# A software-pipelined attention and tree-FFN kernel: slots taken in twos, another engine for one DMA, and new job times

**Profile.** How to read it: one execution, slowest core, us unless ns; L and a number is a source line. 1 busy time by engine, 2 the same in 40 slices (tenths; PEclk the granted TensorE clock), 3 DMA queues, 4 the chain that set the end, 5 groups by cost and what they waited for, 6 DMA issues and landing times.

```text
span 546.3 us, 23649 instructions
## 1 busy us (share of the span) xinstructions
PE 477.5 (87%) x9075; PEld 322.5 (59%) x9075; DVE 418.0 (77%) x1468; ACT 435.0 (80%) x1226; POOL 180.5 (33%) x402
## 2 busy tenths in 40 slices
PE   1457789999999999999999999999999999998963
PEld 1334555666666666666666666666666666666653
DVE  4247677889888888888888988888888888886351
ACT  1322688888898998888888899998888888887863
POOL 6100012233333333333333333333233333233262
PEclk9986899999999999999999999999999999999995
DMA  2033343333333333333333333333333333220001
GB/s 67 29 108 102 100 121 106 89 105 96 104 109 98 93 102 104 107 107 102 101 96 102 103 105 110 89 94 110 97 111 104 91 110 104 87 66 14 13 10 29
DMA packets 59585, 49.10 MB, mean 90 GB/s; under 512 B 11090, under 2 KB 53330, under 8 KB 59474
## 3 DMA queue, kind: packets, MB, share of 16 engines
q1 hardware_dynamic: 53138, 46.81, 28.8%
q10 hardware_dynamic: 6336, 0.79, 0.9%
HBM read 30.02 MB, written 16.78 MB: 86 GB/s over the span
## 4 chain that ended last, share of the span: by engine, by line
DVE 38%; PE 20%; issue 19%; ACT 13%; ACTq 3%; DMA 3%; SPq 2%; POOL 2%; DVEq 0%; POOLq 0%
DVE mx L730 6%; DVE mx L737 5%; PE misc L780 5%; PE smax L780 5%; ACT u L571 4%; DVE tree L672 4%; DVE tree L668 3%; DVE rest L691 3%; ACT xn L485 3%; DVE mx L725 3%; ACT probs L600 3%; ACTq L529 3%; DVE mx L733 2%; PE pvps L780 2%; PE sexp L780 2%
## 5 line engine op out<-in xcount | busy, mean ns | idle before, releaser
L600 ACT ACTIVATE probs<-sexp 128x512 f32<-128x512 f32 x320 | 192.8, 605 | 12.3 <-PE sexp L780 11.7
L780 PE MATMUL smax<-kd,qs 48*64 48x256 bf16 (+3 forms) x2048 | 127.3, 234 | 0.0
L780 PE MATMUL sexp<-qs,kd 51*64 51x256 bf16 (+3 forms) x2048 | 124.5, 231 | 0.0
L780 PE MATMUL smax<-mask,identb 64*64 64x256 bf16 (+1 forms) x640 | 89.4, 276 | 15.6 <-DMA qs<-spill 4.9
L780 PE MATMUL pvps<-probs,vaug 128*32 128x256 f32 (+3 forms) x2048 | 96.1, 305 | 0.0
L725 DVE TENSOR_REDUCE mx<-smax 128x2 f32<-128x512 f32 x128 | 85.5, 668 | 9.4 <-PE smax L780 9.2
L397 POOL TENSOR_TENSOR rstd<-vare,neghalf 128x2 f32<-128x2 f32 x128 | 88.9, 695 | 10.0
L780 PE MATMUL sexp<-identb,mask 64*64 64x256 bf16 (+1 forms) x640 | 88.1, 272 | 1.3 <-ACT probs L600 0.7
L780 PEld LDWEIGHTS smax<-kd,qs 48*64 48x64 bf16 x2048 | 87.6, 109 | 0.4
L780 PEld LDWEIGHTS sexp<-qs,kd 51*64 51x64 bf16 x2048 | 85.8, 107 | 0.0
L730 DVE TENSOR_REDUCE mx<-smax 128x2 f32<-128x384 f32 x128 | 70.5, 550 | 16.4 <-PE smax L780 16.3
(11 more groups left out here) (106 smaller groups left out, 1019.9 us busy)
## 6 DMA issues: line engine op xcount, KB each, us to landing
spill<-parts SPq DMA_DIRECT2D x32, 384.0 KB, 2.8
kd<-spill SPq DMA_DIRECT2D x64, 96.0 KB
qs<-spill SPq DMA_DIRECT2D x64, 96.0 KB
xin<-in_L_attn_x_dram SPq DMA_DIRECT2D x32, 128.0 KB, 2.6
kd<-spill SPq DMA_DIRECT2D x64, 64.0 KB
qs<-spill SPq DMA_DIRECT2D x64, 64.0 KB
out_dram<-outb SPq DMA_DIRECT2D x32, 128.0 KB, 1.9
kd<-spill SPq DMA_DIRECT2D x64, 32.0 KB
```

Source lines behind the costliest of these rows:

```text
L600: nc.scalar.activation(probs[b.two][:, n, :], sexp[n % 2][:, :], ACT.Exp, scale=float(DK) ** -0.5).then_inc(exp_done, 1)
L780: return nc.tensor.matmul(dst, lhsT, rhs, start=start, stop=stop, skip_group_check=True)
```

**Starting point.**

| what | value |
|---|---|
| median of 3 runs | 550.56 us (548.48 to 551.21) |
| the profiled execution | 548.13 us, its span 546.3 us |
| busy share of the span | TensorE 87%, VectorE 77%, ScalarE 80%, GpSimd 33% |
| chain of waits, share of the span | VectorE 38%, TensorE 20%, issue 19%, ScalarE 13%, ScalarE's DMA issues 3% |
| loop iterations | 40: 32 batches and 8 to drain |

**Task.**

```python
def attn(x, w_qkv, w_o):
    Q, K, V = einsum('bsm,qhkm->qbhsk', x, w_qkv)
    scores = einsum('bhsk,bhtk->bhst', Q, K) / sqrt(d_k)
    probs = softmax(where(causal, scores, -inf))
    return einsum('bsd,md->bsm', heads_joined(probs @ V), w_o)

def ffn(x, Wq, routers, leaf_keys, leaf_values, Wout_w, Wout_b):
    gate = sigmoid((x @ Wq.T) @ routers.T)          # 255 gates for a row
    lp = ones(rows, 256)
    for level in range(8):                          # product of branch probabilities
        lp = lp * branch(gate, level)
    return (lp @ leaf_values) @ Wout_w.T + Wout_b

x = x + layernorm(attn(layernorm(x), w_qkv, w_o))
x = x + layernorm(ffn(layernorm(x), Wq, routers, leaf_keys, leaf_values, Wout_w, Wout_b))
```

**Change tried.**

- TensorE, VectorE and ScalarE go through the slots in twos: first the jobs of both slots, then the units of both (and, on TensorE, the products with V after them). The order of the jobs within a pair of slots is written anew on ScalarE and VectorE, with the exponentials and the maxima last or nearly last.
- The two DMAs that put the rows of maxima into `qs` are issued by SyncE, between the spill and the stack, instead of ScalarE.
- The input of a batch is loaded a step ahead; the first one and the weights before the loop.
- All times are set anew. GpSimd has times of its own (T_RSTD). The levels of the tree are grouped in another way. The last time is 90 instead of 98, so that the loop has 39 iterations.

The diff, cut to its core:

```diff
-T_LOAD = 0
-T_LN1_STATS, T_LN1_NORM = 4, 7
-J_XT = 9
-J_QK, T_QK_REST, T_QK_MID, T_QK_LOW, T_SPILL, T_STACK = 11, 12, 13, 14, 16, 19
-J_V = 27
-T_MAX = 28
-T_MSPLIT = 38
-J_M, T_MROWS = 41, 42
-T_EXP = 46
-T_PV = (50, 53, 56, 59)
-T_ORAW = 60
+T_LOAD = -4
+T_LN1_STATS, T_RSTD1, T_LN1_NORM = 2, 3, 8
+J_XT = 10
+J_QK, T_QK_REST, T_QK_MID, T_QK_LOW, T_SPILL, T_STACK = 15, 16, 16, 18, 19, 22
+J_V = 19
+T_MAX = 30
+T_MSPLIT = 40
+J_M, T_MROWS = 44, 45
+T_EXP = 48
+T_PV = (52, 54, 58, 60)
+T_ORAW = 62
 J_O = 64
-J_OT, J_Y = 66, 68
-T_LN2_STATS, T_LN2_NORM, T_X1 = 68, 70, 69
-T_LN3_STATS = 71
-J_X1T, J_Z = 72, 79
-T_TREE = 79
-J_LPT, J_RET = 86, 94
-T_LN4_STATS, T_LN4_NORM, T_OUT, T_STORE = 94, 96, 96, 98
+J_OT, J_Y = 66, 69
+T_RSTD2, T_LN2_NORM, T_X1 = 69, 70, 71
+T_LN3_STATS, T_RSTD3 = 72, 73
+J_X1T, J_Z = 74, 77
+T_TREE = (76, 76, 78, 78, 78, 78, 80, 80)
+J_LPT, J_RET = 83, 84
+T_RSTD4, T_LN4_NORM, T_OUT, T_STORE = 84, 88, 88, 90
...
+    def pair(self, first, time):
+        return self.batch(first, time) or self.batch(first + 1, time)
...
         def _(sp):
+            sp.dma_start(xin[0][:, :, :], x_v[0]).then_inc(x_loaded[0], 16)
...
+                    b = st.batch(slot, T_MROWS)
+                    if b:
+                        sp.wait_ge(mrows_ready, b.count(1, 1))
+                        for ab in range(2):
+                            rows = slice(64 * ab + STACK, 64 * ab + STACK + MROWS)
+                            sp.dma_start(qs[b.four][rows, :, :].rearrange("p h t -> p (h t)"),
+                                         mrows[b.two][:, 64 * ab:64 * ab + 64]).then_inc(mrows_in[b.two], 16)
                     b = st.batch(slot, T_STACK)
...
         def _(act):
-                for slot in range(SLOTS):
-                    b = st.batch(slot, T_LN1_NORM)
+                for first in range(0, SLOTS, 2):
+                    b = st.pair(first, T_LN1_NORM)
...
-                    b = st.batch(slot, T_MROWS)
-                    if b:
-                        act.wait_ge(mrows_ready, b.count(1, 1))
-                        for ab in range(2):
-                            rows = slice(64 * ab + STACK, 64 * ab + STACK + MROWS)
-                            act.dma_start(qs[b.four][rows, :, :].rearrange("p h t -> p (h t)"),
-                                          mrows[b.two][:, 64 * ab:64 * ab + 64]).then_inc(mrows_in[b.two], 16)
...
+                    for slot in (first, first + 1):
+                        for n in range(UNITS):
+                            b = st.batch(slot, T_EXP + UNIT_SLOT[n])
...
         def _(pe):
-                for slot in range(SLOTS):
-                    bank = misc[slot % MISC_BANKS]
+                for first in range(0, SLOTS, 2):
+                    both = (first, first + 1)
+                    for slot in both:
+                        bank = misc[slot % MISC_BANKS]
...
+                    for slot in both:
+                        for n in range(UNITS):
...
+                    for slot in both:
+                        for j in range(4):
                             b = st.batch(slot, T_PV[j])
```

More of the change, by code:

```diff
@@ L322, in _ @@
         def _(sp):
+            sp.dma_start(xin[0][:, :, :], x_v[0]).then_inc(x_loaded[0], 16)
+            for j, src in enumerate(w_src):
+                sp.dma_start(wraw[:, j, :], src).then_inc(w_loaded, 16)
+            sp.dma_start(rraw[:, :], routers[128:NODES, :]).then_inc(w_loaded, 16)
+            sp.dma_start(bias0[:, :], Wout_b.rearrange("(a d) -> a d", a=1)).then_inc(bias_loaded, 16)
             for st in steps():
@@ L487, in _ @@
                                                  ).then_inc(xn_ready, 1)
-                    b = st.batch(slot, J_XT)
+                    b = st.pair(first, T_LN4_NORM)
+                    if b:
+                        act.wait_ge(rstd_step[3], b.count(2, 2))
+                        if b.has(2):
+                            act.wait_ge(out_ready, b.count(1, -1))
+                        act.wait_ge(ret_ready, b.count(1, 1))
+                        scale_rows(3, b, retn[b.two], ret[b.two], retn_ready)
@@ new lines, in _ @@
+                    b = st.pair(first, T_ORAW)
+                    if b:
+                        act.wait_ge(pv_ps, b.count(4, 4))
+                        if b.has(2):
+                            act.wait_ge(o_ps, b.count(1, -1))
+                        copy(oraw[b.two][:, :], pvps[:, :]).then_inc(oraw_ready, 1)
+                    b = st.pair(first, J_OT)
+                    if b:
+                        act.wait_ge(oT_ps, b.count(1, 1))
+                        if b.has(2):
+                            act.wait_ge(y_ps, b.count(1, -1))
+                        copy(oT[b.two][:, :], misc[J_OT % MISC_BANKS][:, 0:256]).then_inc(oT_ready, 1)
@@ new lines, in _ @@
+                    b = st.pair(first, J_M)
+                    if b:
+                        act.wait_ge(m_ps, b.count(1, 1))
+                        if b.has(2):
+                            act.wait_ge(mrows_in[b.two], b.turns_of(2, 32, 2))
+                        copy(mrows[b.two][:, :], m_view(J_M)).then_inc(mrows_ready, 1)
+                    b = st.pair(first, J_RET)
+                    if b:
+                        act.wait_ge(ret_ps, b.count(1, 1))
+                        mean_squares(3, b, misc[J_RET % MISC_BANKS])
+                        copy(ret[b.two][:, :, :].rearrange("p t n -> p (t n)"), misc[J_RET % MISC_BANKS][:, 0:256]
+                             ).then_inc(ret_ready, 1)
@@ new lines, in _ @@
+                    b = st.pair(first, J_X1T)
+                    if b:
+                        act.wait_ge(x1T_ps, b.count(1, 1))
+                        if b.has(2):
+                            act.wait_ge(z_ps, b.count(1, -1))
+                        copy(x1T[b.two][:, :], misc[J_X1T % MISC_BANKS][:, 0:256]).then_inc(x1T_ready, 1)
+                    b = st.pair(first, J_Z)
+                    if b:
+                        act.wait_ge(z_ps, b.count(1, 1))
+                        act.wait_ge(rstd_step[2], b.count(2, 2))
+                        if b.has(2):
+                            act.wait_ge(tree_step, b.count(TREE, -TREE))
+                        for t in range(2):
+                            last = nc.scalar.activation(u[b.two][:, t, :], misc[J_Z % MISC_BANKS][:, GATES * t:GATES * t + GATES],
+                                                        ACT.Tanh, scale=rstd[2][b.two][:, t:t + 1])
+                        last.then_inc(u_ready, 1)
@@ L489, in _ @@
+                    b = st.pair(first, J_XT)
                     if b:
@@ L493, in _ @@
                             act.wait_ge(v_ps, b.count(1, -1))
-                        copy(xT[b.two][:, :], misc[slot % MISC_BANKS][:, 0:256]).then_inc(xT_ready, 1)
-                    b = st.batch(slot, J_QK)
-                    if b:
[L497 to L506, removed]
+                        copy(xT[b.two][:, :], misc[J_XT % MISC_BANKS][:, 0:256]).then_inc(xT_ready, 1)
+                    b = st.pair(first, J_V)
                     if b:
@@ L515, in _ @@
                             last = copy(vaug[b.four][rows, :, :, 16 * ab:16 * ab + DK],
-                                        misc[slot % MISC_BANKS][rows, 0:256].rearrange("p (s h d) -> p s h d", s=STRIPS, d=DK))
+                                        misc[J_V % MISC_BANKS][rows, 0:256].rearrange("p (s h d) -> p s h d", s=STRIPS, d=DK))
                         last.then_inc(v_ready, 1)
-                    b = st.batch(slot, J_M)
+                    b = st.pair(first, J_QK)
                     if b:
-                        act.wait_ge(m_ps, b.count(1, 1))
+                        act.wait_ge(qk_ps, b.count(1, 1))
@@ L531, in _ @@
[L531 to L542, removed]
@@ L543, in _ @@
-                    b = st.batch(slot, J_Y)
+                            act.wait_ge(spilled[b.two], b.turns_of(2, 16, 2))
+                        copy(parts[b.two][:, 0::3, :], misc[J_QK % MISC_BANKS][:, :].rearrange("p (a n) -> p a n", a=2)
+                             ).then_inc(hi_ready, 1)
+                    b = st.pair(first, J_Y)
                     if b:
                         act.wait_ge(y_ps, b.count(1, 1))
-                        mean_squares(1, b, misc[slot % MISC_BANKS])
-                        copy(y[b.two][:, :, :].rearrange("p t n -> p (t n)"), misc[slot % MISC_BANKS][:, 0:256]
+                        mean_squares(1, b, misc[J_Y % MISC_BANKS])
+                        copy(y[b.two][:, :, :].rearrange("p t n -> p (t n)"), misc[J_Y % MISC_BANKS][:, 0:256]
@@ L548, in _ @@
                              ).then_inc(y_ready, 1)
-                    b = st.batch(slot, T_LN2_NORM)
+                    b = st.pair(first, J_LPT)
+                    if b:
+                        act.wait_ge(lpT_ps, b.count(1, 1))
+                        if b.has(2):
+                            act.wait_ge(ret_ps, b.count(1, -1))
```

(203 more changed lines are left out.)

213 lines of the change are left out of this document (18 added, 195 removed).

**Forecast.** In-order queues run almost full, TensorE and ScalarE sharing the path, bound the steady part. 0.53 us saved in about 30 full steps, 16 us, plus at most 1 us for the loop: 550.6 - 17 = 534 us, between 519 and 549.

**Effect.** New time over old: 1.1952, so slower.

The changed kernel took 657.13 us (median of 4; 656.89 to 657.70) where the kernel before took 549.78 us beside it: a ratio of 1.1952, 95% interval 1.1921 to 1.1984. It is 107 us slower. The instructions are the same 23649; what grew is the time in which engines stand, and the time of a matmul.

The account below looks back on a forecast made before the run.

Parts of the forecast that it names:

- ScalarE shares the path, with the issue of its two DMAs counted as load, and taking it off saves half a microsecond per step: Steady step: ScalarE's real load 14.3 us of 14.83, DMA issue's 1.05 us gap included; issuing from SyncE saves 0.53 us.
- TensorE's 14.1 us per step are the next floor: Steady step: with the issue off ScalarE, TensorE's 14.1 us of busy time remains; new step taken as 14.3 us.
- Taking slots in twos hides part of TensorE's 0.7 us of idle time per step: TensorE, steady steps: small jobs ahead of two units let consumers work under the units, hiding part of 0.7 us idle.
- The fill and the tail cost about the same: Before and after the steady part: chains of the same dependent operations; one loop step fewer worth 1 us at most.
- The way to a slower kernel: rows of maxima late behind the spill: SyncE's queue: maxima rows behind 384 KB spill; exponentials waiting 0.5 us beyond the gain, about 566 us; slower chance 0.16.

**Why the prediction was wrong.**

The main cause of the measured outcome is one distance in the new table of times. The last level of the tree (T_TREE 80, done by VectorE at the end of its fifth pair of slots, behind that pair's maxima) and the transposes of the leaf probabilities (leaf transposes) that read it (J_LPT 83, at the head of TensorE's sixth pair) have nothing between them. TensorE stands 1.98 us for it in each step, then VectorE stands for TensorE, and the two work one after the other. Setting these transposes and what follows them one step later, in two lines of times, took the changed kernel from 657.13 to 553.13 us; giving the kernel before a short distance of this kind, by starting its tree three slots later and changing nothing else, took it from 548.27 to 680.64 us. In the kernel before, the last level ended 1.77 us ahead of the transposes:

```profile
290.40 0.41 DVE L672 SCALAR_TENSOR_TENSOR right<-u,tree 128x256 f32<-128x256 f32 x1
```

```profile
292.58 0.33 PE L939 MATMUL misc<-ident,tree 128*128 128x128 f32 x1 [0.19 <-DVE rest L691]
```

A step of the changed kernel is 18.79 us on the mean, against 15.08 us with the transposes a step later: 3.7 us more. The stop is 1.98 us. It takes the place of one of 0.46 us that TensorE, in the kernel with the later transposes, has right behind them for the maxima; so 1.5 us of it are new. Behind it TensorE runs for some time at its lower clock. From the leaf transposes to the end of the product with the leaf values it took 4.24 and 4.89 us in two steps, and 2.56 us at clock 1.00 in a variant without the stop, with the transposes a step later and the last two tree levels in later slots (columns as in the stretches above; first the changed kernel, then the variant):

```profile
304.80:309.04 4.24, 4.24 (x44) 2.77 (x48) 1.18 (x3) 1.66 (x4) 0.73 (x1) 0.60 0.38 128
323.27:328.16 4.89, 4.89 (x44) 3.32 (x48) 1.18 (x3) 1.66 (x4) 0.73 (x1) 0.50 0.36 117
```

```profile
300.66:303.22 2.56, 2.56 (x43) 1.77 (x40) 2.02 (x8) 2.15 (x6) 0.93 (x2) 1.00 0.25 62
```

That is 1.7 to 2.3 us. Stop and clock make 3.2 to 3.8 us, so they cover the 3.7 us. TensorE's busy time in the whole run agrees: 514.5 us, against 453.3 us for the same matmuls with the transposes a step later, 1.9 us for each of 32 batches. With the last level moved ahead of the maxima, in the changed kernel, the stop was 0.77 us in each step; steps took 17.06 us in a part of the run with the clock at 0.92 and 15.52 us in a part at 1.00, which puts the clock at 1.5 us there.

The steps of the prediction, one by one:

- *ScalarE shares the path, with the issue of its two DMAs counted as load, and taking it off saves half a microsecond per step.* Wrong. With this part alone, the DMAs issued by SyncE in the kernel before, the kernel took 547.69 us against 548.23. The prediction overruled the view, which named a TensorE transpose as what ended ScalarE's gap, since the issue ended only 0.10 us before. The gap stayed, at 0.80 us, without the issue: the view was right. In the kernel before, the chain of waits does run through the issue, but only in about every second step. In the others it runs from VectorE's normalised heads over that transpose and scores on TensorE to ScalarE's gates and back to VectorE's tree:

```profile
282.92 0.41 PE misc L910 x2
...
297.60 0.73 ACTq L529
```

With the issue gone the chain took the second way in every step, and the step was 14.82 instead of 14.83 us. The two ways are about equally long, so taking one away saved nothing. The prediction had only the first.
- *TensorE's 14.1 us per step are the next floor.* Not reached. With the tree handed over early, TensorE's busy time was 13.4 us of a step, and the step was 15.08 us, held by VectorE's 9.55 us and TensorE's 5.46 us of work that follow each other. The step was never a sum on one engine. The Trainium skill, page "Perfetto Trace Analysis", section "Identifying the Most-Contended Engine", takes the engine with the highest occupancy as the one to optimise first, but judges TensorE's headroom by MFU (its share of peak arithmetic) and by the busy share of its weight loads, not by matmul busy time. This case's trace agrees in so far as matmul busy time misled: it fell by 0.7 us of a step, the weight loads stayed at 9.4 to 9.7 us, and the step rose by 0.25 us. The same page of the Trainium skill, section "Optimization Strategy", asks which semaphore ends each gap and what will update it; that question finds the cause here, in the row of the leaf transposes, whose 1.98 us of idleness the last level of the tree ended.
- *Taking slots in twos hides part of TensorE's 0.7 us of idle time per step.* This is the step that failed most: the prediction gave the twos only a gain, and put the hand-over from the tree to its transposes, which the new times shortened, at nothing without a reason. The runs showed a wait of 1.98 us there in each step, 62.4 us in all, and a lower clock behind it. The prediction took a property of the pattern for a property of the schedule. In pairs, what VectorE does last in a pair comes behind two slots of maxima, and the transposes stand first in TensorE's pair, so a distance of three slots (80 to 83) is no distance at all; that is read from the program, and the same times without pairs were not tried. The prediction held the times of producer and consumer against each other for the rows of maxima alone, though the diff had them all in one table.
- *The fill and the tail cost about the same.* Not what decided: the difference arises in every step of the steady part.
- *The way to a slower kernel: rows of maxima late behind the spill.* The kernel did get slower, but not this way. With these DMAs issued by ScalarE again the changed kernel took 658.42 us in one run; as it stands, TensorE waits for them 2.3 us in the whole run.

What stays open: with the transposes a step later the changed kernel was still 0.9% slower than the one before, and with the last two tree levels in later slots as well it was 0.95% faster. The first is read as the round of VectorE's crowded slots and TensorE's remaining ones. The second shortened the step by 0.42 us where 0.9 were forecast: VectorE's part of the round fell by 1.80 us and TensorE's grew by 1.34 us. Both are read from the chain of waits, and neither was tried by itself. What the pairs, the new order and the earlier loads each do to the time was not separated.

**What to carry to other kernels.**

In a static schedule on in-order engines, put the time of each producer beside that of its consumer, and add what stands ahead of the producer within its slot; one distance that is too short can set the step, whatever the mean load. What a hand-over with no slack costs is not just its own wait: here a stop of 1.98 us in place of one of 0.46 us made a step 3.7 us longer, since TensorE went on at a lower clock, while one of 0.77 us with the clock at 1.00 made it only 0.44 us longer. Before work is taken off a queue, see whether a second way of the same length runs beside it: here it did, and two DMA issues of 1.53 us in each step, moved to an idle engine, were worth nothing. Where a pipeline has room for one more stage in flight, a full step of distance is cheap: here it cost one more turn of the loop and gave back 104 us.

**What the runs showed of the hardware.**

Behind a stop of 1.98 us TensorE's granted clock fell to 0.50, that is 1.2 GHz, after it had shown 1.00 ahead of the stop, and was back at 1.00 some 5 us later; this came back in the next step. With the leaf transposes a step later, where stops of 0.86, 0.44 and 0.46 us came in each step, the clock stayed at 1.00 from 100 to 530 us, and a single stop of 1.91 us, for the stacks' DMA from 495.15 to 497.06 us, left it there. So a stop of about 2 us is not enough by itself to say what the clock will do. With the last level ahead of the maxima in the changed kernel, where the longest stops were 0.77 and 0.86 us, one run had both: a clock of 0.92 over 195 us and 1.00 over the next 130 us. Its steps from 176.87 to 470.24 us took either 17.0 to 17.4 us or 15.5 us, and none took a time between. What made it change over was not found.
